# A macaron block on one core: the first layer's mix folded into its weights for three sequences, the last sequence in halves, new orders

**Trace summary.** The page is one execution under the profiler, slowest core; times in us unless marked ns, Lnnn a source line. Parts: engine busy times, 40 slices in busy tenths (PEclk is TensorE's granted clock), DMA queues, the critical chain, the costliest instruction groups (busy, mean ns, idle before and its releaser), DMA issues.

```text
span 246.6 us, 6711 instructions
## 1 busy us (share of the span) xinstructions
PE 228.7 (93%) x2454; PEld 169.6 (69%) x2454; DVE 203.6 (83%) x509; ACT 158.2 (64%) x306; POOL 135.1 (55%) x239
## 2 busy tenths in 40 slices
PE   0796899999999999999999999999999999999891
PEld 0475677576766776786686687678679697779670
DVE  3589779987899698779979877688987897888895
ACT  3333546789997896848879768856884866323330
POOL 4722766727555755726784764473454954562424
PEclk9999599999999999999999999999999999999997
DMA  6800010732651251250170143100063000001002
GB/s 203 306 0 1 4 42 21 201 104 64 164 139 43 74 141 45 75 143 4 47 197 18 45 126 89 45 0 3 18 160 107 3 0 3 19 5 44 1 24 64
DMA packets 18864, 17.20 MB, mean 70 GB/s; under 512 B 1808, under 2 KB 18320, under 8 KB 18832
## 3 DMA queue, kind: packets, MB, share of 16 engines
q1 hardware_dynamic: 18112, 15.15, 22.4%
q10 hardware_dynamic: 720, 1.63, 1.8%
HBM read 3.14 MB, written 1.05 MB: 17 GB/s over the span
## 4 chain that ended last, share of the span: by engine, by line
PE 77%; DVE 13%; DMA 4%; issue 3%; ACT 1%; SPq 0%; DVEq 0%; POOL 0%; POOLq 0%
PE G L367 18%; PE G L403 12%; PE G L333 10%; PE G L300 6%; PE Dn L381 6%; PE S L350 5%; PE G L282 5%; PE G L324 4%; DMA x_in<-in_x_dram 4%; PE G L289 3%; PE S L344 3%; PE G L391 2%; DVE hm L1090 1%; DVE z_stats L1042 1%; DVE xm L1062 1%
## 5 line engine op out<-in xcount | busy, mean ns | idle before, releaser
L732 POOL TENSOR_TENSOR A<-A 128x512 f32<-128x512 f32 x32 | 43.6, 1363 | 62.9 <-DVE A L1141 46.0
L367 PE MATMUL G<-A,V 128*32 128x256 f32 (+1 forms) x1024 | 48.1, 327 | 0.0
L1141 DVE SCALAR_TENSOR_TENSOR A<-A,causal 128x1024 f32<-128x1024 f32 x32 | 39.8, 1243 | 7.7 <-ACT A L872 7.6
L367 PEld LDWEIGHTS G<-A,V 128*32 128x32 f32 x1024 | 30.6, 110 | 16.5 <-issue 3.1
L333 PE MATMUL G<-wvT,xaT 128*128 128x512 f32 x64 | 33.0, 596 | 0.5 <-DVE rest L1148 0.3
L872 ACT ACTIVATE A<-S 128x1024 f32<-128x1024 f32 x32 | 32.9, 1028 | 0.0
L403 PEld LDWEIGHTS G<-woT,yT 128*128 128x128 f32 x256 | 29.6, 192 | 2.0 <-issue 1.9
L403 PE MATMUL G<-woT,yT 128*128 128x128 f32 x256 | 30.0, 275 | 0.0
L819 ACT ACTIVATE V<-G 128x512 f32<-128x512 f32 x32 | 18.6, 596 | 10.3 <-PE G L333 10.1
L300 PEld LDWEIGHTS G<-second,hT 99*128 99x128 f32 x192 | 23.2, 191 | 2.0 <-issue 1.4
L300 PE MATMUL G<-second,hT 99*128 99x128 f32 x192 | 24.4, 276 | 0.1
(11 more groups left out here) (89 smaller groups left out, 425.6 us busy)
## 6 DMA issues: line engine op xcount, KB each, us to landing
qs<-parts SPq DMA_DIRECT2D x48, 128.0 KB, 2.4
ks<-parts SPq DMA_DIRECT2D x48, 128.0 KB, 2.4
out_dram<-x_in SPq DMA_DIRECT2D x8, 128.0 KB, 1.8
x_in<-in_x_dram SPq DMA_DIRECT2D x1, 640.0 KB, 9.1
second<-in_second_dram ACTq DMA_DIRECT2D x1, 589.5 KB, 6.4
woT<-in_wo_dram SPq DMA_DIRECT2D x1, 512.0 KB, 9.8
wvT<-in_wv_dram ACTq DMA_DIRECT2D x1, 512.0 KB, 8.3
x_in<-in_x_dram SPq DMA_DIRECT2D x1, 256.0 KB, 3.9
```

Source lines behind the costliest of these rows:

```text
L367: mm = pe.matmul(g_[HALF * j:HALF * (j + 1), L * e + P * key:L * (e + 1)], V[n % NX][:, key, col:col + HALF], a[:, 1:3, j, :] if key == 0 ...
L732: pool.tensor_tensor(a[:, 3, :, :], a[:, 2, :, :], a[:, 0, :, :], ALU.add).then_inc(sum_ready, 1)
L1141: dve.scalar_tensor_tensor(v, v, 1.0, wide, ALU.add, ALU.mult).then_inc(masked, 1)
```

**Timings so far.**

| what | before |
| --- | --- |
| median of three runs | 248.39 us |
| the profiled execution's own time | 248.28 us |
| its span in the profile | 246.6 us |
| TensorE products busy | 228.7 us (93%) |
| VectorE busy | 203.6 us (83%) |
| ScalarE busy | 158.2 us (64%) |
| GpSimd busy | 135.1 us (55%) |
| chain that ended last, by engine | PE 77%, DVE 13%, DMA 4%, issue 3% |
| TensorE's first wait for a normalised input | 6.3 us |
| TensorE's wait for the second weights | 1.2 us |

**Reference program.**

```python
def _mix(x, mix_kernel):
    xp = jnp.pad(x, ((0, 0), (1, 1), (0, 0)))
    return mix_kernel[0] * xp[:, :-2] + mix_kernel[1] * xp[:, 1:-1] + mix_kernel[2] * xp[:, 2:]
...
x_mixed = _mix(x, mix_kernel)
h = jnp.einsum('bsd,pdm->bspm', x_mixed, W1) + b1
stacked_paths = jnp.einsum('bspm,pmd->bspd', h, W2) + b2
scores = jnp.tanh(x_mixed @ Wo1 + bo1) @ Wo2 + bo2
idx = jnp.argmax(scores, axis=-1)
weights = jax.nn.one_hot(idx, P, dtype=stacked_paths.dtype)
collapsed = jnp.einsum('bspd,bsp->bsd', stacked_paths, weights)
return _layernorm(x + collapsed, gamma, beta)
...
x = x + 0.5 * _L0_ffn_ref(_layernorm(x, axis=-1), ...)
x = x + _L0_attn_ref(_layernorm(x, axis=-1), ...)
x = x + 0.5 * _L0_ffn_ref(_layernorm(x, axis=-1), ...)
```

**Change tried.** For the first three sequences of the first layer the mix is no longer made on ScalarE and VectorE. ScalarE scales the joined weights of gate and paths by each of the three taps (`tap_weights`, in space that the attention uses later), and TensorE sums three products of shifted inputs, with a zero column at either edge of the input. The first sequence's first normalisation moves to VectorE, which subtracts the mean and multiplies in one operation a tile. The last sequence of the last layer goes in two halves from `path_out` to the store. TensorE starts with 13 products of the identity with itself, and 2 more follow its first transposes. The orders of all engines are new, in front, step and tail; some waits that other waits imply are dropped, and `divide` waits for the output product of the sequence before.

```diff
+FOLDED = 3
...
             def gate_hidden(n, f):
                 if f == IN and n == 0:
-                    pe.wait_ge(first_loaded, 16)
+                    pe.wait_ge(tapped_ready, 1)
+                    pe.wait_ge(edges_ready, 1)
...
                 for j in range(NT):
+                    if f == IN and n < FOLDED:
+                        for t in range(3):
+                            mm = pe.matmul(g_[DM * j:DM * (j + 1), 0:P], tapped[:, t, 0:DM],
+                                           xm_wide[n][:, P * j + t:P * (j + 1) + t], start=(t == 0), stop=(t == 2),
+                                           skip_group_check=True)
+                        continue
...
             def path_hidden(n, f, j):
...
+                if f == IN and n < FOLDED:
+                    for t in range(3):
+                        mm = pe.matmul(g_[:, 0:HID], xm_wide[n][:, P * j + t:P * (j + 1) + t], tapped[:, t, DM:],
+                                       start=(t == 0), stop=(t == 2))
+                    mm.then_inc(done, 1)
+                    return
...
+            def path_out_half(n, f, j):
+                g_, done = fill(pe, "w2", f, n, j)
+                await_drained(pe, "ht", f, n, j)
+                for c in range(3):
+                    mm = pe.matmul(g_[:, 0:D], hT[f][n % 2][0:KCH, j, P * c:P * (c + 1)], w2[0:KCH, c, :],
+                                   start=(c == 0), stop=(c == 2))
+                mm.then_inc(done, 1)
+
+            def keep_busy(count):
+
+                for _ in range(count):
+                    pe.matmul(S[:, 0, 0:P], ident[:, :], ident[:, :], start=True, stop=True)
...
             def front():
+                keep_busy(13)
                 transpose_in(0, IN)
+                keep_busy(2)
+                gate_hidden(0, IN)
+                path_hidden(0, IN, 0)
+                gate_scores(0, IN)
+                transpose_in(1, IN)
                 path_biases()
-                gate_hidden(0, IN)
-                gate_scores(0, IN)
-                path_hidden(0, IN, 0)
-                transpose_in(1, IN)
...
+            def tap_weights():
+                act.wait_ge(first_loaded, 16)
+                for t in range(3):
+                    ins = act.activation(tapped[:, t, :], wo1_w1, ACT.Copy, scale=mix[:, t:t + 1])
+                ins.then_inc(tapped_ready, 1)
...
             def centre_tap(n, f):
...
+                if f == IN and n < FOLDED:
+                    copy(xm[f][n][:, :], g_[:, 0:L]).then_inc(done, 1)
+                    return
...
+            def norm_in(n, f):
+
+                dve.wait_ge(in_rstd[f], n + 1)
+                for i in range(NT):
+                    ins = dve.tensor_scalar(xn[f][n % NX][:, i, :], source(f, n)[:, i, :], moments[f][n][:, i, 0:1],
+                                            rstd[f][n][:, i:i + 1], ALU.subtract, ALU.mult)
+                ins.then_inc(xn_ready[f], 1)
...
+            def add_paths_half(n, f, j):
+
+                g_, done = take(dve, "w2", f, n, j)
+                z_ = z[f][n % 2]
+                if j == 0:
+                    dve.wait_ge(x_new_ready[f], n - 1)
+                dve.tensor_tensor(z_[:, j, :], g_[:, 0:D], xn[f][n % NX][:, j, :], ALU.add).then_inc(done, 1)
+                await_drained(dve, "w2", f, n, j)
+                link.then(dve.bn_stats(z_stats[f][n % 2][:, j, :], z_[:, j, :]))
+                dve.bn_aggr(z_moments[f][n % 2][:, j, :], z_stats[f][n % 2][:, j, :]).then_inc(half_moments_ready, 1)
...
             def divide(n, i):
...
+                if n and i == 0:
+                    await_filled(dve, "o", n - 1)
...
-                path_out(7, OUT)
+                path_out_half(7, OUT, 0)
+                path_out_half(7, OUT, 1)
```

More of the change, by code:

```diff
@@ L86, in macaron @@
         moments = per_layer("moments", NSEQ, [P, NT, 2])
-        minus_mean = per_layer("minus_mean", NSEQ, [P, NT])
+        minus_mean = [sb(f"minus_mean{f}", [P, NSEQ, NT]) for f in (IN, OUT)]
         rstd = per_layer("rstd", NSEQ, [P, NT])
@@ L90, in macaron @@
         xn = per_layer("xn", NX, [P, NT, D])
-        xm = per_layer("xm", NX, [P, L])
+        xm_wide = [sb(f"xm_wide{i}", [P, L + 2]) for i in range(NX)]
+        xm = [[t[:, 1:L + 1] for t in xm_wide], [sb(f"xm{i}", [P, L]) for i in range(NX)]]
         th = per_layer("th", 2, [P, P])
@@ L183, in macaron @@
         w1 = first[:, FIRST_AT["w1"]]
+        wo1_w1 = first[:, FIRST_AT["wo1"].start:FIRST_AT["w1"].stop]
         gamma_half = second[:, SECOND_AT["gamma"]]
@@ L193, in macaron, with await_emptied @@
         fills = [0] * NRING
+        seen_emptied = {}
+        def await_emptied(eng, b, n):
+            if seen_emptied.get((eng, b), 0) < n:
+                seen_emptied[eng, b] = n
+                eng.wait_ge(emptied[b], n)
         def fill(pe, name, *which):
             b = sum(fills) % NRING
-            if fills[b]:
-                pe.wait_ge(emptied[b], fills[b])
+            await_emptied(pe, b, fills[b])
             fills[b] += 1
@@ L355, in values @@
                 m = NG * n + g
-                for i in range(4):
-                    if g == 0:
-                        await_drained(pe, "v", n, i)
+                if g == 0:
+                    await_drained(pe, "v", n, 3)
                 pe.wait_ge(masked, m + 1)
@@ L385, in spread_den @@
             def spread_den(n, i):
-                if n == 0:
+                if n == 0 and i == 0:
                     pe.wait_ge(const_ready, 1)
-                pe.wait_ge(rden_parts_ready, n + 1)
+                if i == 0:
+                    pe.wait_ge(rden_parts_ready, n + 1)
                 g_, done = fill(pe, "b", n, i)
@@ L444, in step @@
+                only(path_out, k + 2, IN)
+                only(project_v, k - 1, 0)
+                only(project, k - 1, 1)
+                only(scores, k - 3, 2)
+                only(project_v, k - 1, 1)
+                only(gate_hidden, k + 4, IN)
                 only(spread_den, k - 4, 0)
-                only(scores, k - 2, 1)
+                only(path_hidden, k - 7, OUT, 0)
                 only(project_v, k - 1, 2)
-                only(transpose_hidden, k - 7, OUT, 1)
-                only(project, k, 1)
+                only(scores, k - 3, 3)
@@ new lines, in step @@
+                only(values, k - 3, 0)
+                only(sums, k - 3, 0)
+                only(path_hidden, k - 8, OUT, 1)
+                only(values, k - 3, 1)
+                only(sums, k - 3, 1)
+                only(transpose_seq, k)
+                only(transpose_hidden, k + 3, IN, 0)
+                only(transpose_in, k - 6, OUT)
+                only(spread_den, k - 4, 1)
+                only(gate_scores, k + 4, IN)
+                only(scores, k - 2, 0)
+                only(transpose_hidden, k + 3, IN, 1)
@@ L481, in step @@
-                only(project, k + 1, 0)
-            def tail():
+                only(project, k, 0)
+                only(scores, k - 2, 1)
+                only(transpose_hidden, k - 9, OUT, 1)
+                only(path_out, k - 8, OUT)
+                only(transpose_in, k + 5, IN)
+                only(gate_scores, k - 6, OUT)
+                only(path_hidden, k + 4, IN, 1)
+                only(transpose_hidden, k - 8, OUT, 0)
+            def tail():
+                transpose_hidden(0, OUT, 0)
+                project_out(3)
+                path_hidden(0, OUT, 1)
+                scores(5, 2)
+                path_hidden(1, OUT, 0)
+                transpose_hidden(0, OUT, 1)
+                project_v(7, 0)
+                transpose_in(2, OUT)
+                scores(5, 3)
+                spread_den(4, 0)
+                values(5, 0)
+                sums(5, 0)
+                path_out(0, OUT)
+                project(7, 1)
+                scores(6, 0)
+                values(5, 1)
+                gate_hidden(2, OUT)
+                sums(5, 1)
+                values(5, 2)
+                sums(5, 2)
+                spread_den(4, 1)
+                project_v(7, 1)
@@ L484, in tail @@
                 scores(6, 1)
-                spread_den(4, 0)
+                values(5, 3)
+                sums(5, 3)
+                path_hidden(1, OUT, 1)
                 project_v(7, 2)
+                transpose_hidden(1, OUT, 0)
+                scores(6, 2)
+                project_out(4)
                 transpose_hidden(1, OUT, 1)
-                sums(5, 3)
-                values(5, 3)
-                gate_hidden(2, OUT)
+                transpose_in(3, OUT)
+                scores(6, 3)
@@ L509, in tail @@
+                path_out(1, OUT)
+                gate_scores(3, OUT)
+                transpose_hidden(2, OUT, 0)
+                spread_den(5, 1)
+                scores(7, 1)
                 sums(6, 2)
-                gate_hidden(3, OUT)
+                values(6, 3)
                 sums(6, 3)
-                values(6, 3)
-                scores(7, 1)
-                spread_den(5, 1)
```

(287 more changed lines are left out.)

316 lines of the change are left out of this document (116 added, 200 removed).

**Estimate beforehand.** TensorE was taken to bound the kernel from about 31 us, VectorE's chain the front before. Terms +9 - 3 - 3.2 - 1.2 - 0.3 - 1 - 0.7 gave about -0.5, with 1.5 us more gain: 246.4 us, range 243.0 to 250.0 us.

**Effect.** The edit cost 2.0% of the run time.

The kernel got slower: 253.58 us median of four runs (252.88 to 253.72), against 248.68 us for the kernel before on the same chip. The ratio is 1.0199, with a 95% interval of 1.0153 to 1.0244. The prediction said 246.4 us and at most 250.0 us.

What follows compares the result with a forecast made beforehand.

Steps and rivals of the forecast that it cites:

- The new orders may take half of the 1.4 us that TensorE still idles: Between 43 and 240 us, the engines' new orders were to remove half of TensorE's 1.4 us of idle time, counted as 0.7 us.
- The long middle: From about 31 us on TensorE was said to be always busy at full clock, so moving other engines' work there gains nothing.
- The strongest way to the other side: In the front, the clock still falls and added products run at half speed: 3.4 us returned, some 2 us more, about 251.5 us.
- Nine us of added products: First layer, three sequences: 12 more 288-column products at 0.55 us and 12 more gate products at 0.2 us, 9 us together.
- TensorE's idle time and low clock in the front: Up to about 37 us: 3 of 3.5 idle us and most of 3.4 us lost to low clock were to come back.
- the wait of 1.2 us for the bias weights: At the front, bias products no longer waiting for their weights were to gain 1.2 us.
- The shorter first normalisation: In the front, a shorter first normalisation was to gain 0.3 us.
- One us from halves at the end: At the end, the last sequence in halves was to overlap additions, statistics, centring and scaling, some 3 us, gaining about 1 us.
- 1.5 us more "for products that overlap better in a denser front": In the front, a further gain of 1.5 us was put on top of the summed terms for better overlapping products.

**Why the prediction was wrong.**

The main cause of the slowdown is a store that held SyncE's queue. In the new orders the store of sequence 0 stands ahead of the last two stack transfers of sequence 7, and the VectorE operation that the store waits for was moved from 176.8 to 187.8 us. The data of those transfers was ready at 173.5 us; they left at 188.9 and 189.6 us, TensorE stopped for 3.0 us at the score products that need them, and then worked at half clock until about 199 us. With those transfers put ahead of the store and nothing else changed, the kernel took 247.86 us in place of 253.58 us, against 248.26 us before the change. The Trainium skill, "DMA: Bandwidth & Descriptors", section "Anatomy of one DMA — SWDGE (gpsimd) path", whose steps are those of a transfer issued by GpSimd, says that DMA engines do not wait on semaphores and that the wait happens on the issuing sequencer; the trace agrees for SyncE's queue, where transfers that were ready at 173.5 us were issued 0.5 us behind the store, which had waited for VectorE.

Of the 5.72 us that the store's place cost, 3.57 us are the stop and 2.15 us the half clock after it, by the medians: with the stop filled by 13 products of the identity, the kernel took 251.43 us and its clock stayed at 1.00. The split is rough, as the runs differ at their start. In the traces, from the start of the first transposes to the start of the last products, the kernel after took 238.29 us (6.05 to 244.34), with the stop filled 235.46 us (6.78 to 242.24) and with the store moved 232.27 us (7.24 to 239.51), which makes it 3.2 us for the stop and 2.8 us for the half clock.

Step by step:

- **"The new orders may take half of the 1.4 us that TensorE still idles": this step failed.** The prediction took the new orders of all engines as a gain of 0.7 us and had no term for a transfer that they make late; it did not follow SyncE's queue through the change. What the runs showed is a loss of 5.72 us at one place in that queue. The long middle was right to be called TensorE's, but that a stretch is bound by TensorE says only that nothing is late there now. The new orders made a transfer late in it. The kernel before had about 1.7 us to spare at the same place: its last transfer was issued at 186.30 us, landed some 2.4 us later and was used at 190.39 us. With the store moved the orders still gave nothing there: TensorE's idle time from 43 to 240 us is then 0.14 + 0.64 + 0.67 = 1.45 us, against 1.44 us before the change.
- **The strongest way to the other side named a fall of the clock, but at the wrong place.** It was put in the front, after a thin start. There the clock held at 1.00; it fell after the new stop, which began at 189 us. The prediction's 251.5 us for that case is below the measured time (its own terms, 246.4 + 3.4 + 2, come to 251.8 us).
- **Nine us of added products: right.** The prediction priced 12 more products for the paths and 12 more for the gate, which the folded mix needs, at 9 us. In the kernel after they show as these groups (busy us, mean ns; two records a product, so 36 records are 18 products, 12 of them new): the paths, the gate, and the products of the identity:

```profile
L311 PE MATMUL G<-yT,xm_wide 128*128 128x288 f32 x36 | 10.3, 422 | 0.0
L291 PE MATMUL G<-xm_wide,yT 128*32 128x128 f32 x36 | 3.2, 275 | 0.1
L348 PE MATMUL S<-ident 128*128 128x128 f32 x30 | 5.2, 346 | 1.6 <-POOL ident L721 1.6
```

  10.3 x 12/18 + 3.2 x 12/18 = 6.9 + 2.1 = 9.0 us.
- **TensorE's idle time and low clock in the front pay for them: right.** From 9 to 31 us TensorE idles 0.5 us in place of 3.5 us, the granted clock from 24 to 37 us is 1.00, and the wait of 1.2 us for the bias weights is gone. With the identity products of the start left out the clock from 24 to 31 us still reads 1.00, so this gain does not hang on them. The shorter first normalisation, put at 0.3 us, lets the first transposes start at 5.64 us there in place of 6.33 us before the change; with the identity products they start behind those, at 6.05 to 7.24 us.
- **Missing from the sum: the slow start.** The first products of the kernel before ran at about half speed, which the granted clock did not show. The identity products stand at the start of the kernel after, so that they run slowly in place of the first real products. Leaving them out, with the store moved, cost 1.81 us (249.67 against 247.86 us). With this term, with all 3.4 us of clock, and without the orders, the halves and the 1.5 us below, the sum is 9.0 - 3.0 - 3.4 - 1.2 - 0.3 - 1.8 = -0.7 us; the kernel with its store moved is 0.4 us below the one before, which is no clear difference (ratio 0.9964 to 1.0003). Only the 1.8 us of these is measured by a run of its own; the others are read from traces or, the 0.3 us, kept as forecast.
- **One us from halves at the end: wrong.** With the store moved and the last sequence whole again the kernel took 247.70 us, with halves 247.86 us. The halves could not start early: VectorE was still busy with sequences 5 and 6 until 245.94 us, when TensorE's last product had ended too. And halves of these operations don't take half the time: the addition of a half took 0.30 us where a whole one took 0.44 us before the change, and its statistics 0.31 us where both took 0.50 us. The last half's scaling also came behind an idle 0.52 us of VectorE. From the first addition to the end of the last scaling the halves took 249.84 - 246.04 = 3.8 us, the whole sequence before the change 244.29 - 241.28 = 3.0 us.
- **1.5 us more "for products that overlap better in a denser front": nothing shows it.** It was taken off the time without a row to rest on. Without it the prediction's terms (they add up to -0.4 us) give 248.0 us, which is what the kernel takes with the store moved, 247.86 us; that is luck in part, as the orders and the halves gave nothing and the slow start was not in the sum.

**What to carry to other kernels.**

A change of orders is read queue by queue: for each transfer or store that waits, look what stands behind it and who needs that next, and how much time the kernel before had to spare there. A store with a late source goes behind every load or shuffle whose data is ready; here that swap of lines is worth 5.7 us. A stop of TensorE in a full stretch can cost more than its own length: here a stop of 3.0 us was followed by some 7 us at half clock, which by itself cost 2 to 3 us. A piece cut in halves gains only if the engine that takes the first half is free when it is ready; here VectorE was not.

**What the runs showed of the hardware.**

A granted clock of 1.00 does not mean full speed at the start of a program. With the 13 and 2 products of the identity left out, TensorE's first three products of 288 columns took 3.18 us from 8.69 us on, and the next three of the same shape, from 12.95 us on, took 1.72 us, both in stretches whose granted clock reads 1.00. A ratio of 1.8 would fit the lower of the clock's two levels (1.2 and 2.4 GHz), but no run shows what slowed them. The kernel before shows it too: its pairs of transposes take 0.63 to 0.66 us until 14 us and 0.38 us at 32 us. How long this lasts differs between executions: the same 13 products of the identity, from 1.6 us on, took 4.61 us in the profile of the changed kernel and 5.79 us in that of the same kernel with its store moved, and the first transposes behind them start at 6.05 and 7.24 us.
